# The keys-and-values stage: first phases of both batches, then both second phases, with a folded second norm and double angles

### Which function is being tuned?

```python
def _L1_attn_ref(X, W_in, b_in, W_out, b_out, gamma, beta):   # X is a layernorm of the stream
    Xn = _layernorm(X, gamma, beta)
    Q, K, V = jnp.split(Xn @ W_in + b_in, 3, axis=-1)
    K, V = _rotary(K, ROT_DIM), _rotary(V, ROT_DIM)            # ROT_DIM = 256 of 512
    A = jnp.sum(_cos_sim(K) * _cos_sim(V), axis=-2)            # one row of 512 for each batch
    A = 0.5 * A + 0.5
    Y = (A[:, None, :] * Q) @ W_out + b_out
    return Y + X
x = x + _L1_attn_ref(_layernorm(x), ...)
```

### What was edited?

Both first phases run first (32 tiles in one row), then both second phases. The kept transposed tiles get room for both batches; the loops are written out in full. The second normalisation is folded into the scale and shift of the first (two square roots of one variance) and applied by ScalarE; the sum of x and its norm is not kept but worked out again by ScalarE from x loaded a second time. Even and odd elements of the rotated half are laid apart in memory, and rotation is applied to products of key and value with cosine and sine of the double angle. VectorE accumulates the scaled products of a batch in memory; the 128x1 products with TensorE are done once per batch. The mixed matrix of batch 0 is made a quarter at a time between tiles of batch 1's first phase, that of batch 1 between tiles of batch 0's second phase. Weights of keys and values are loaded in four pieces, and products for their bias stand between those of tile 0; the query bias is worked out by VectorE in tiles 4 to 12. x is loaded three tiles ahead, before the angles. The removed lines are the body of the stage as printed above; the diff, cut to its core:

```diff
+def keyvalue_stage(nc, stage, const, x, w_kv, w_qT, w_out, b_kv, b_q, b_out, gamma, beta, beta_row, angles, x_out):
...
+        NX = 4
...
+        xb = mem.sb("xb", [P, NX, D])
+        y2 = xb[:, 2:4, :]
+        yT = mem.sb("yT", [P, NT, D])
...
+        m_hi, m_lo = (m_hi0, wk_hi[:, :, 0:D]), (m_lo0, wk_lo[:, :, 0:D])
...
+        bkv, bo = mem.sb("bkv", [P, 2, D]), mem.sb("bo", [P, B, D])
...
+        prod, acc = mem.sb("prod", [P, D]), mem.sb("acc", [P, B, D])
...
+        m_ps = mem.ps("m", [P, D])
...
+        SUMS_AT, PARTS_AT = NB, NB + 2
+        LATE_PARTS = 2
+        LEAD = 3
         @block.sync
         def _(sp):
...
+            load(0)
+            load(1)
...
+            for t in range(LEAD):
+                sp.wait_ge(sm["y2_rdy"], t + 1)
+                load(t + 2)
+                if t < 2:
+                    load_angles(t)
+            for t in range(NT):
+                if t + LEAD + 2 < NT:
+                    sp.wait_ge(sm["y2_rdy"], t + LEAD + 1)
+                    load(t + LEAD + 2)
+                if t == 0:
+                    for to, src in ((bet_row, beta_row.partition_broadcast(P)), (wq[:], w_qT), (wo[:], w_out)):
+                        sp.dma_start(to, src).then_inc(sm["wo_in"], 16)
+                if t == 2:
+                    sp.wait_ge(sm["bk_rdy"], 1)
+                    sp.dma_start(bo[:, 0, :], b_out.partition_broadcast(P)).then_inc(sm["bo_in"], 16)
+                if t + 2 < NT:
...
+                    load_angles(t + 2)
...
+            sp.wait_ge(sm["y2_rdy"], NT)
+            reload(0)
+            reload(1)
+            sp.wait_ge(sm["tr_rdy"], NT)
+            reload(2)
+            reload(3)
...
+            sp.dma_start(bo[:, 1, :], b_out.partition_broadcast(P)).then_inc(sm["bo_in"], 16)
+            for t in range(NT):
+                sp.wait_ge(sm["ob_rdy"], t + 1)
+                sp.dma_start(x_out[bass.ds(t * P, P), :], ob[:, t % 2, :]).then_inc(o_st[t % 2], 16)
+                if t + NX < NT:
+                    reload(t + NX)
...
         @block.tensor
         def _(pe):
...
+            def turn(t):
+                k = t % 2
                 pe.wait_ge(sm["y2_rdy"], t + 1)
...
                 for c in range(DC):
                     ins = pe.transpose(tr[:, k, c * P:(c + 1) * P], y2[:, k, c * P:(c + 1) * P], const["ident"][:])
                 ins.then_inc(sm["tr_rdy"], 1)
...
+            def keysvalues(t):
+                k = t % 2
...
+                    pe.wait_ge(sm["tlo_rdy"], t + 1)
...
+                for c in range(DC):
+                    if t == 0:
+                        bias(c)
+                        pe.wait_ge(sm["tlo_rdy"], t + 1)
+                        pe.wait_ge(sm["wlo_rdy"], c + 1)
+                    for h in range(2):
                         w = (wk_hi[:, c, h * D:(h + 1) * D], wk_lo[:, c, h * D:(h + 1) * D])
                         for n, (a, bb) in enumerate(products((t_hi[:, k, c * P:(c + 1) * P], t_lo[:, k, c * P:(c + 1) * P]), w)):
                             ins = pe.matmul(kv_ps[:, k, h, :], a, bb, start=(c == 0 and n == 0), stop=(c == DC - 1 and n == 2))
                 ins.then_inc(sm["kv_rdy"], 1)
...
+            def bias(c):
+                pe.wait_ge(sm["bet_rdy"], DC)
+                pe.wait_ge(w_in[c], 16)
+                for h in range(2):
+                    ins = pe.matmul(kv_ps[:, 1, h, :], bet_w[:, c, :], raw[:, c * 2 + h, :], start=(c == 0), stop=(c == DC - 1))
+                if c == DC - 1:
+                    ins.then_inc(sm["bk_rdy"], 1)
...
+            def mixed(b, m):
                 pe.wait_ge(sm["wo_in"], 48)
                 pe.wait_ge(sm["aw_rdy"], DC * (b + 1))
+                if b or m:
+                    pe.wait_ge(sm["mlo_rdy"], DC * b + m)
+                if b and not m:
+                    pe.wait_ge(sm["b_kept"], b)
                 for c in range(DC):
+                    ins = pe.matmul(m_ps[:], wq[:, c, m * P:(m + 1) * P], aw[:, c, :], start=(c == 0), stop=(c == DC - 1))
+                ins.then_inc(sm["m_rdy"], 1)
...
+            def out(t):
+                b, k, o = t // NB, t % 2, t % 4
+                pe.wait_ge(sm["olo_rdy"], t + 1)
...
+                else:
...
+                if t % NB == 0:
+                    pe.wait_ge(sm["mlo_rdy"], DC * (b + 1))
+                for c in range(DC):
+                    for n, (a, bb) in enumerate(products((t_hi[:, k, c * P:(c + 1) * P], t_lo[:, k, c * P:(c + 1) * P]), (m_hi[b][:, c, :], m_lo[b][:, c, :]))):
+                        ins = pe.matmul(kv_ps[:, o // 2, o % 2, :], a, bb, start=(c == 0 and n == 0), stop=(c == DC - 1 and n == 2))
+                ins.then_inc(sm["o_rdy"], 1)
+            turn(0)
+            turn(1)
+            keysvalues(0)
+            for t in range(NT):
+                if t + 2 < NT:
+                    turn(t + 2)
+                if t == SUMS_AT + 1:
+                    sums(0)
+                if t + 1 < NT:
+                    keysvalues(t + 1)
+                if PARTS_AT <= t < PARTS_AT + DC:
+                    mixed(0, t - PARTS_AT)
...
+            for t in range(NT):
+                out(t)
+                if t == 0:
+                    sums(1)
+                if LATE_PARTS <= t < LATE_PARTS + DC:
+                    mixed(1, t - LATE_PARTS)
...
         @block.gpsimd
         def _(pool):
...
+            for c in range(DC):
+                pool.dma_start(raw[:, 2 * c:2 * c + 2, :], w_kv[:, 2 * c:2 * c + 2, :]).then_inc(w_in[c], 16)
+            pool.memset(eps2[:], LN_EPS * LN_EPS).then_inc(sm["eps_rdy"], 1)
+            for t in range(NT):
+                k = t % 2
+                keys, values = kv[:, k, 0, :], kv[:, k, 1, :]
+                pool.wait_ge(sm["kv_kept"], t + 1)
+                pool.wait_ge(cs_in[k], 16 * (t // 2 + 1))
+                pool.tensor_tensor(pr[:, 0:2, :], keys[:, 0:ROT].rearrange("p (h d) -> p h d", h=2), values[:, 0:ROT].rearrange("p (h d) -> p h d", h=2), ALU.mult).then_inc(sm["pr_rdy"], 1)
+                pool.tensor_tensor(pr[:, 2, :], keys[:, 0:HR], values[:, HR:ROT], ALU.mult).then_inc(sm["pr_rdy"], 1)
+                pool.tensor_tensor(pr[:, 3, :], keys[:, HR:ROT], values[:, 0:HR], ALU.mult).then_inc(sm["pr_rdy"], 1)
...
+                pool.tensor_tensor(dx[:, 0, :], pr[:, 0, :], pr[:, 1, :], ALU.subtract).then_inc(sm["dx_rdy"], 1)
...
+                pool.tensor_tensor(prod[:, 0:HR], pr[:, 0, :], pr[:, 1, :], ALU.add).then_inc(sm["rot_rdy"], 1)
...
+                pool.tensor_tensor(dx[:, 1, :], pr[:, 2, :], pr[:, 3, :], ALU.add).then_inc(sm["dx_rdy"], 1)
...
+                pool.tensor_tensor(dx[:], dx[:], cs[:, k, :].rearrange("p (n d) -> p n d", n=2), ALU.mult).then_inc(sm["turn_rdy"], 1)
...
+                pool.tensor_tensor(prod[:, HR:ROT], dx[:, 0, :], dx[:, 1, :], ALU.subtract).then_inc(sm["rot_rdy"], 1)
         @block.scalar
         def _(act):
...
+            def roots(t):
+                k = t % 2
                 act.wait_ge(sm["mv_rdy"], t + 1)
...
+                act.activation(sd[:, k, 0:1], mv[:, k, 1:2], ACT.Sqrt, bias=const["eps"][:]).then_inc(sm["sd_rdy"], 1)
+                act.activation(sd[:, k, 1:2], mv[:, k, 1:2], ACT.Sqrt, bias=eps2[:], scale=1.0 + LN_EPS).then_inc(sm["sd_rdy"], 1)
+            def normalise(t):
+                k = t % 2
+                act.wait_ge(sm["shift_rdy"], t + 1)
...
+                act.activation(y2[:, k, :], xb[:, k, :], ACT.Identity, bias=shift_x[:, t, 1:2], scale=rs[:, k, 1:2]).then_inc(sm["y2_rdy"], 1)
...
+            def squares(t):
+                k = t % 2
+                act.wait_ge(sm["kv_kept"], t + 1)
+                for h in range(2):
+                    act.activation(junk, kv[:, k, h, :], ACT.Square, accum_out=sq[:, k, h:h + 1]).then_inc(sm["sq_rdy"], 1)
+                    act.wait_ge(sm["sq_rdy"], t * 2 + (h + 1))
...
+                act.activation(nrm[:, k, :], sq[:, k, :], ACT.Sqrt).then_inc(sm["nrm_rdy"], 1)
+            def mixed(b, m):
+                act.wait_ge(sm["m_rdy"], b * DC + m + 1)
+                act.activation(m_hi[b][:, m, :], m_ps[:], ACT.Copy, scale=gam[:, m:m + 1]).then_inc(sm["mhi_rdy"], 1)
...
+            for t in range(NT):
+                if t + 2 < NT:
+                    high(t + 2)
+                    keep(t + 2)
+                if t + 3 < NT:
+                    roots(t + 3)
+                squares(t)
+                if t + 3 < NT:
+                    normalise(t + 3)
+                if PARTS_AT <= t < PARTS_AT + DC:
+                    mixed(0, t - PARTS_AT)
...
+            def whole(t):
...
+                act.activation(xb[:, t % NX, :], xb[:, t % NX, :], ACT.Identity, bias=shift_x[:, t, 0:1], scale=scale_x[:, t:t + 1]).then_inc(sm["xy_rdy"], 1)
...
+            act.wait_ge(sm["yT_rdy"], NT)
+            high_again(0)
+            high_again(1)
+            whole(0)
+            for t in range(NT):
+                if t + 2 < NT:
+                    high_again(t + 2)
```

(124 more changed lines are left out.)

394 lines of the change are left out of this document (159 added, 235 removed).

### What does the profiler show before the change?

The page is one execution under the profiler, slowest core; times in us unless marked ns, Lnnn a source line. Parts: engine busy times, 40 slices in busy tenths (PEclk is TensorE's granted clock), DMA queues, the critical chain, the costliest instruction groups (busy, mean ns, idle before and its releaser), DMA issues. The chain is left out here.

```text
span 5276.4 us, 92166 instructions
## 1 busy us (share of the span) xinstructions
PE 4912.6 (93%) x32168; PEld 3652.6 (69%) x32169; DVE 2943.4 (56%) x4843; ACT 2236.9 (42%) x4516; POOL 2367.3 (45%) x1716
## 2 busy tenths in 40 slices
PE   5999986899999999999998699997999978879999
PEld 4788865555555555555556588886899956668999
DVE  5222227677777777777754522223655576855544
ACT  5222222266666666666662422223544322325433
POOL 1544514188888888888880235542111042620000
PEclk7999997799999999999999799998999989889999
DMA  6223328433333333333335623323333121131111
GB/s 212 82 89 95 101 76 261 134 76 74 71 76 72 76 72 76 76 75 71 75 64 164 188 86 103 94 93 130 113 97 97 59 73 45 45 113 45 51 53 35
DMA packets 247952, 486.59 MB, mean 92 GB/s; under 512 B 31058, under 2 KB 85330, under 8 KB 247124
## 3 DMA queue, kind: packets, MB, share of 16 engines
q0 software_dynamic: 62080, 218.14, 17.9%
q1 hardware_dynamic: 185556, 264.13, 15.1%
HBM read 253.05 MB, written 121.63 MB: 71 GB/s over the span
## 5 line engine op out<-in xcount | busy, mean ns | idle before, releaser
L1324 DVE TENSOR_REDUCE attend_mx<-attend_am_ps 128x1 f32<-128x1024 f32 x1024 | 1215.6, 1209 | 361.9 <-PE attend_am_ps L1204 361.8
L1311 POOL TENSOR_TENSOR attend_pairs<-attend_pt 128x1024 f32<-128x1024 f32 x512 | 1261.3, 2464 | 307.8 <-ACT attend_pt L1295 307.3
L1295 ACT ACTIVATE attend_pt<-attend_sc_ps 128x512 f32<-128x512 f32 x2048 | 1113.3, 595 | 648.3 <-PE attend_sc_ps L1193 603.4
L1193 PE MATMUL attend_sc_ps<-attend_qst,attention_kst 98*128 98x512 f32 x2048 | 801.3, 432 | 7.1 <-ACT attend_pt L1295 7.1
L1204 PE MATMUL attend_am_ps<-attention_kst,attend_qst 96*128 96x512 f32 x2048 | 666.3, 408 | 12.1 <-DMA attend_qst<-q_parts 8.7
L1193 PEld LDWEIGHTS attend_sc_ps<-attend_qst,attention_kst 98*128 98x128 f32 x2048 | 345.0, 188 | 374.5 <-ACT attend_pt L1295 264.0
L1222 PE MATMUL attend_pv_ps<-attend_pt,attention_v 128*32 128x256 f32 x8192 | 549.3, 385 | 0.4 <-ACT attend_pt L1295 0.4
L715 DVE TENSOR_TENSOR expert_ac<-expert_gu_ps,expert_gl 128x512 f32<-128x512 f32 x144 | 99.7, 692 | 669.2 <-ACT expert_gl L679 669.1
L1204 PEld LDWEIGHTS attend_am_ps<-attention_kst,attend_qst 96*128 96x128 f32 x2048 | 392.1, 193 | 115.7 <-DVE attend_mx L1324 44.7
L1738 DVE SCALAR_TENSOR_TENSOR ffn_hf<-ffn_gu_ps,ffn_us,ffn_sg 128x256 f32<-128x256 f32 x352 | 170.7, 485 | 376.5 <-ACT ffn_sg L1665 373.5
L1665 ACT ACTIVATE ffn_sg<-ffn_gu_ps,ffn_gs 128x256 f32<-128x256 f32 x352 | 167.2, 475 | 502.3 <-PE ffn_gu_ps L1599 501.6
(11 more groups left out here) (326 smaller groups left out, 9422.7 us busy)
## 6 DMA issues: line engine op xcount, KB each, us to landing
attend_pairs<-attend_pairs POOLq DMA_DIRECT2D x192, 512.0 KB
weights_raw<-experts_dram POOLq DMA_DIRECT2D x76, 512.0 KB
ys<-expert_ob SPq DMA_DIRECT2D x144, 256.0 KB
attend_qst<-q_parts SPq DMA_DIRECT2D x192, 128.0 KB
yn<-route_yb SPq DMA_DIRECT2D x64, 256.0 KB
ffn_xb<-x SPq DMA_DIRECT2D x64, 256.0 KB
ffn_rb<-x SPq DMA_DIRECT2D x64, 256.0 KB, 3.3
weights_lo<-experts_dram SPq DMA_DIRECT2D x24, 512.0 KB, 7.9
```

Source lines behind the costliest of these rows:

```text
L1193: pe.matmul(sc[:, g, :], kst[0:KROWS + 2, b * S + kt * P:b * S + (kt + 1) * P], qst[0:KROWS + 2, k, hh:hh + 4, :], start=True, stop=True). ...
L1295: act.activation(pt[:, u % RING, g * 4 * P:(g + 1) * 4 * P], sc[:, g, :], ACT.Exp, scale=HD ** -0.5).then_inc(p_rdy, 1)
L1311: pool.tensor_tensor(pairs[:, j, :], pt[:, 2 * p % RING, :], pt[:, (2 * p + 1) % RING, :], ALU.add).then_inc(pair_rdy, 1)
L1324: dve.tensor_reduce(mx[:, u // 2, u % 2:u % 2 + 1], am[:, u % 2, :], AX.X, ALU.max).then_inc(mx_rdy, 1)
```

### How long did it take before?

| what | value |
|---|---|
| time, median of 3 | 5278.43 us |
| profiled execution: its own time, its span | 5278.07 us, 5276.4 us |
| mean granted clock | 0.954 |
| TensorE, VectorE, ScalarE, GpSimd busy | 93%, 56%, 42%, 45% |
| last product of the stage ahead | about 4226 us |
| first product with keys' weights (line 1930) | 4258.5 us |
| last one | 4631 us |
| last second-phase product | about 4711 us |
| products of the next stage begin | about 4728 us |
| TensorE busy in 4410:4440 and 4440:4480 | 27.8 of 30 us, 40 of 40 us |
| wait of ScalarE for line 1967, eight times | 44.3 us in total |
| TensorE's granted clock in 4500:4620, by 20 us | 0.98, 0.84, 0.84, 0.91, 1.00, 0.86 |
| idle of TensorE ahead of line 1920, VectorE's part, 4215:4725 | 27.5 us |

### What did the forecast say?

VectorE was taken to pace the first phases before. After: first phases 214 + second phases 87 + mixing 24 + wait 12 + head 24 + tail 12 = 373 us instead of about 490, so 5161; predicted 5155, range 5122 to 5198.

### Faster or slower?

Run time went down by 2.3%.

| | before | after |
|---|---|---|
| time, median (range) | 5279.99 us (5275.93 to 5281.57, 4 runs) | 5157.17 us (5155.05 to 5158.99, 4 runs) |
| ratio, 95% interval | | 0.9771 (0.976 to 0.9783) |
| profiled execution: time, span | | 5155.05 us, 5153.5 us |
| last product of the stage before to last product of the second phases | 4226.15 to 4711.00 = 484.85 us | 4226.85 to 4586.52 = 359.67 us |

The kernel became 122.8 us faster. The stage of the keys and values alone, from trace to trace, is 125.2 us shorter, so the gain lies there.

What follows compares the result with a forecast made beforehand.

Steps and rivals of the forecast that it cites:

- VectorE sets the pace before, at 9.4 us a tile; without the scalings its work is 5.5 to 6 us: First phases: VectorE, busy 17.7 of 20 us, paces 9.4 us a tile; the change leaves it 5.5 to 6 us.
- 6.7 us a tile after, since ScalarE normalises behind its squares and a transpose can come late: First phases after: TensorE needs 6.0 us, late transposes make it 6.7 us a tile, 214 us for 32 tiles.
- Mixing products keep 2 x 12 us of TensorE: Products formerly between the phases stay on TensorE, now between tiles, at 2 x 12 us.
- One wait of 12 us between the phases: Of the waits between phases one stays, 12 us, for last rotation, accumulate, low part and a slow clock behind them.
- Second phases 87 us, unharmed by the reload of x: Second phases stay at 2.7 us a tile, 32 tiles 87 us, though reloading x doubles about 90 GB/s of traffic.
- Head: products flow 18 us after the start, and 6 us of bias products: Start of the stage: split weights leave about 18 us before products flow, plus 6 us of bias products.
- A total of 373 us in place of about 490, so 5161, and then 5155: Whole stage: terms sum to 373 us against about 490 (4226 to 4716), 117 us less, 5161; 5155 was said.
- a tail of 12 us: End of the stage: a term of 12 us in the sum of 373 us.
- the case that TensorE is never held: First phases: if TensorE never waits, 32 x 0.7 = 22 us less again than 5161.
- some 40 us twice between the phases and 15 where batch 1 begins: Gaps before: 40 us at 4400 to 4440 and 4635 to 4665, about 15 us where batch 1 begins.
- The strongest way to slower: First phases: accumulate, GpSimd's short rotation and ScalarE's list chain above 10.5 us a tile, near 5300 us; slower 0.02.

### Why the time fell by 123 us, and why the forecast of 5155 us fitted

**The main cause.** The first phases of the stage, 32 tiles, went from 8.75 to 6.38 us a tile, which is 71 of the 125 us by which the stage became shorter. Before, two things together held a tile, and the change removed both: the second normalisation on VectorE, and the place of VectorE's eviction of keys and values, behind work that is tied to GpSimd. The eviction releases GpSimd's rotation, six operations over 5.3 to 5.5 us, and what waits for GpSimd stood ahead of the next eviction. With the second normalisation left out, the kernel before became 19.9 us faster. With the eviction placed ahead of the product of the rotated keys (and TensorE's sums behind the next tile's products), both normalisations kept, it became 20.6 us faster, and with both edits 54.3 us faster, at 6.92 us a tile. These 8.75 - 6.92 = 1.83 us a tile are 55 of the 71 us.

How the loop closes in the kernel before is read from its trace and wasn't tested by itself:
```profile
4327.95 1.03 POOL L2019 TENSOR_TENSOR keyvalue_kvc<-keyvalue_kvc,keyvalue_kvs 128x256 f32<-128x256 f32 x1
4328.19 0.80 DVE L2147 TENSOR_TENSOR keyvalue_rr<-keyvalue_rn 128x1 f32<-128x1 f32 x1
...
4328.94 1.26 POOL L1995 TENSOR_TENSOR keyvalue_xy<-keyvalue_xb,keyvalue_yb 128x512 f32 x1
4329.10 1.38 DVE L2099 TENSOR_SCALAR keyvalue_y<-keyvalue_yb,keyvalue_mv,keyvalue_rstd 128x512 f32<-128x512 f32 x1
4330.40 0.41 DVE L2151 TENSOR_TENSOR keyvalue_prod<-keyvalue_kvc 128x256 f32<-128x256 f32 x1
4330.74 1.21 DVE L2170 TENSOR_TENSOR keyvalue_kv<-keyvalue_kv_ps,keyvalue_bkv 128x1024 f32<-128x1024 f32 x1
```
The product of the rotated keys (4330.40) follows VectorE's scaling without a wait, as in all 11 tiles from 4280 to 4380. It is the two operations ahead of it that are tied to GpSimd: the multiply of 128x1 ends with the last sum of the rotation (4328.99 and 4328.98), and the second scaling ends 0.28 us after GpSimd's next sum (4330.48 and 4330.20), with 1.38 us where it takes 0.55 in the next tile. There it is the multiply of 128x1 that is held, 1.24 us long, up to the end of that same sum of GpSimd's. With the second normalisation left out the product itself waits for the rotation (2.5 us over the ten tiles from 4280 to 4360), and the loop is then 8.19 us long.

The changed kernel has both: one normalisation, folded and written by ScalarE, and the product's successor (the accumulate of the tile before) behind the eviction. Its timeline:
```profile
4337.61 0.65 DVE L2179 TENSOR_TENSOR keyvalue_prod<-keyvalue_kv 128x256 f32<-128x256 f32 x1
...
4340.56 1.23 DVE L2172 TENSOR_TENSOR keyvalue_kv<-keyvalue_kv_ps,keyvalue_bkv 128x1024 f32<-128x1024 f32 x1
4341.71 0.16 DVE L2184 RECIPROCAL keyvalue_rn<-keyvalue_nrm 128x2 f32<-128x2 f32 x1
4341.90 0.73 DVE L2186 TENSOR_TENSOR keyvalue_rr<-keyvalue_rn 128x1 f32<-128x1 f32 x1
4342.66 0.92 DVE L2193 SCALAR_TENSOR_TENSOR keyvalue_acc<-keyvalue_prod,keyvalue_rr,keyvalue_acc 128x512 f32<-128x512 f32 x1
```
The accumulate at 4342.66 reads what GpSimd made of the tile before, and it stands behind the eviction, so an eviction no longer waits for an operation that reads GpSimd's result. About 16 us (30 times 6.92 - 6.38) lie between the kernel before with both edits and the changed kernel. There TensorE was full (58.17 of 60 us), and so was GpSimd (56.76). The change takes the products that summed the weighted keys and values off TensorE, 1.0 us a tile, and makes GpSimd's list shorter, from 6.6 to 4.8 us a tile. Which of the two gave the 16 us wasn't tested.

**VectorE sets the pace before, at 9.4 us a tile; without the scalings its work is 5.5 to 6 us.** The first half is the step that missed in the mechanism. VectorE was busy 17.7 of 20 us, but its list alone did not hold the tile: over the ordinary tiles VectorE was busy 7.9 us in 8.8, without the second normalisation 6.9, and the tile lost only 0.5 us; with both normalisations kept and the eviction moved VectorE was busy 7.7 us, and the tile lost 0.7. Part of its work was itself made by the order: with one normalisation it is 6.9 us a tile in the old order and 6.0 in the other. The loop over GpSimd stands nowhere in the forecast as a reason for the old pace. The second half holds: in the changed kernel VectorE is busy 6.0 us a tile. And 9.4 us was the mean of one slow and one ordinary interval (10.15 and 8.74 us); the mean of all 30 is 8.75. A pace read from a single pair of evictions was wrong by 0.65 us a tile: by it the first phases would have given 32 x 2.7 = 86 us, and they gave 71. It did no harm, since the sum was built from what remains, and the total of before was taken from the stage's ends.

**6.7 us a tile after, since ScalarE normalises behind its squares and a transpose can come late.** The mechanism is there, and smaller. The changed kernel has 6.38 us. Its groups from 4280 to 4360, 12.5 tiles:
```profile
L1917 PE MATMUL keyvalue_tr_ps<-all_ident,keyvalue_xb 128*128 128x128 f32 x48 | 7.8, 285 | 4.5 <-ACT keyvalue_xb L2051 4.3
```
TensorE stands 4.3 us in 80 there for ScalarE's normalised tile, 0.34 us a tile on the 6.0 us of its own work. The window of that stretch in the kernel before:
```profile
4280.00:4360.00 80.00, 72.70 (x325) 58.76 (x324) 69.83 (x151) 27.18 (x79) 56.33 (x62) 0.87 0.15 44
```
and in the changed kernel:
```profile
4280.00:4360.00 80.00, 75.14 (x344) 58.90 (x342) 73.35 (x163) 48.01 (x128) 60.05 (x100) 1.00 0.20 60
```
The busy shares hardly tell the two apart (TensorE 72.70 and 75.14, VectorE 69.83 and 73.35 us). What differs is what they hold: ScalarE has gone from 27 to 48 us, the granted clock from 0.87 to 1.00, and the tiles from 9 to 12.5. The clock, too, came back, and isn't the cause: with six idle products a tile added to the kernel before it was 1.00 and the time the same (5277.08 against 5278.80 us), and in the kernel before itself the intervals are 8.8 us where it is 1.00 as where it is 0.84.

How near VectorE still is: with a scaling and statistics put back on it in the changed kernel (1.33 us a tile) the kernel took 5175.85 us, 18.7 more, about 0.6 us a tile.

**Mixing products keep 2 x 12 us of TensorE.** This is the term of the sum that was mis-sized. Each batch has 16 of these products and four for its bias. One quarter of a batch in the changed kernel:
```profile
4379.27 3.59 PE L1963 MATMUL keyvalue_m_ps<-keyvalue_raw,keyvalue_wq 128*128 128x512 f32 x8
```
Four products of plain 32-bit numbers are eight records and 3.59 us, 0.90 us each, so 20 of them are 18 us a batch. Between the tiles of batch 1 they cost 16.1 us over the ordinary intervals (six intervals of 54.4 us in place of 38.3). After the last first phase, the mixing of batch 1 and a start at low clock stretched batch 0's second phase to 64.3 us where batch 1's took 43.5, another 20.8. That is 37 us for 24 said.

**One wait of 12 us between the phases.** It measured 7.6 us, from the last eviction (4471.12) to the first product of the second phase:
```profile
4478.72 0.80 PE L1984 MATMUL keyvalue_kv_ps<-keyvalue_m_hi,keyvalue_t_hi 128*128 128x512 f32 x1 [7.64 <-DVE keyvalue_t_lo L2278]
```
**Second phases 87 us, unharmed by the reload of x.** The plain batch took 43.5 us for 16 tiles, 2.72 us each, while 181 to 215 GB/s were moved, so 87 us holds.

**Head: products flow 18 us after the start, and 6 us of bias products.** The first product of the keys' weights stands at 4244.95, 18.1 us after the stage before; the bias products beside the first tile take TensorE 9.4 us. Up to the first eviction it is 30.25 us, where the forecast has 24 and one tile of 6.7.

So 6.38 for 6.7 us a tile (10 us) and the shorter wait (4 us) were given back by the mixing (13 us), and the sum held while its terms did not.

**A total of 373 us in place of about 490, so 5161, and then 5155.** The 373 us count a tail of 12 us up to the next stage. Up to that stage's first products the changed kernel took 375.8 us (4226.85 to 4602.65), its tail 16.1, so the total of after was right within 3 us. On the same count the kernel before took 501.5 us (4226.15 to 4727.67) and not 490, which leaves out most of its own tail; set against 501.5, the forecast's sum would have given 5150. The last 6 us, from 5161 to 5155, answer to no term: they lean towards the case that TensorE is never held, and it was held 0.34 us a tile. That 5155 lies within 2 us of 5157.17 is luck in good part; that it lies in the range is not.

**Both first phases before both second.** Put back into the old order of phases, the changed kernel took 5182.04 us, 24.9 more. Its gaps between last eviction and first product of the second phase are 31.2 and 30.0 us, against 7.6 once in the new order. The forecast read some 40 us twice between the phases and 15 where batch 1 begins, and kept 36 of these 95 us. The two gaps measured 37.3 and 35.7 us in the kernel before (the forecast's own window for the second, 4635 to 4665, is 30 us long and not 40). In the traces the turnovers, the mixing and the second phases together became 42.6 us shorter, and 15 of these remain in the old order: 11.8 in the two gaps, where the mixing and bias products take TensorE 20.0 us a batch in place of 24.5, and 3.4 at the start of batch 1. The head gives the last 12 us: weights in four pieces and x ahead of the angles. That part wasn't tested by itself.

**The strongest way to slower**, a chain of accumulate, rotation and ScalarE's list above 10.5 us a tile, near 5300 us, didn't come. The accumulate waited for GpSimd 2.8 us in total over 30 executions. Moving ScalarE's normalisation ahead of its squares, which the wait of 0.34 us a tile suggests, wasn't tried.

### What carries over to other kernels?

Before an engine that is 90% busy is called the one that sets the pace, follow one tile round: from its eviction, through the other engine that it releases, to the operation that waits for it, and see what stands behind that operation in order. If the next tile's eviction does, the loop is a limit of its own, and taking work off the full engine buys little until what is tied to the other engine stands behind the eviction (20 us for either edit here, 54 for both). That can be an operation that reads the other engine's result, or one that the trace shows ending together with the other engine's. Read a pace from all intervals of a phase, and price products by the row of their own data type.

### What did the runs show of the hardware?

VectorE's operations took longer here when they started under one of GpSimd's. In the kernel before with only the order changed, the second scaling of 128x512 started just behind a sum of GpSimd's:
```profile
4321.13 1.28 POOL L1995 TENSOR_TENSOR keyvalue_xy<-keyvalue_xb,keyvalue_yb 128x512 f32 x1
4321.22 1.47 DVE L2099 TENSOR_SCALAR keyvalue_y<-keyvalue_yb,keyvalue_mv,keyvalue_rstd 128x512 f32<-128x512 f32 x1
```
It took 1.47 us. The same line in the kernel before, started when GpSimd's operation had ended, took 0.55 us:
```profile
4319.62 1.48 POOL L1995 TENSOR_TENSOR keyvalue_xy<-keyvalue_xb,keyvalue_yb 128x512 f32 x1
4319.88 1.24 DVE L2147 TENSOR_TENSOR keyvalue_rr<-keyvalue_rn 128x1 f32<-128x1 f32 x1
...
4321.22 0.55 DVE L2099 TENSOR_SCALAR keyvalue_y<-keyvalue_yb,keyvalue_mv,keyvalue_rstd 128x512 f32<-128x512 f32 x1
```
Even a multiply of one number per partition, here the second row, takes 1.24 us when it starts under GpSimd's operation, and ends as that one ends (4321.12 and 4321.10). In the changed kernel, behind the last tile, the like of it starts 0.20 us ahead of the end of GpSimd's and takes 0.22:
```profile
4474.39 0.63 POOL L2025 TENSOR_TENSOR keyvalue_dx<-keyvalue_pr 128x128 f32<-128x128 f32 x1
...
4474.82 0.22 DVE L2186 TENSOR_TENSOR keyvalue_rr<-keyvalue_rn 128x1 f32<-128x1 f32 x1
```
The Trainium skill, page "SBUF — State Buffer", section "SBUF: two separate sides", has VectorE and GpSimd share one pair of ports as an exclusive lock: a VectorE operation with two inputs in SBUF, or in a two-port mode, that starts under one of GpSimd's waits until that one has ended. The two multiplies agree. The scaling at 4321.22 agrees in part: it ended 0.28 us after GpSimd's (4322.69 and 4322.41), sooner than its whole 0.55 us would. In the first phases that means that VectorE's list grows or shrinks with its place against GpSimd's: from 4280 to 4360 the one-column multiply has a mean of 1.04 us in the kernel before and 0.70 us in the one with the order changed, while the scaling went the other way, from 0.92 to 1.33 us.

A granted clock below full didn't mean a loss here: restored to 1.00 by idle products, it gained nothing. Nor does TensorE's waiting alone tell it. From 4280 to 4360 TensorE waited for the normalised tile 7.1 us (longest 1.8) in the kernel before, at a granted clock of 0.87, and 13.9 us (longest 1.8) in the changed kernel with work put back, at 1.00. What makes the difference wasn't found.
